# Token routing and scattering in two halves, with 80 expert tiles spread from round 2 on

## The edit

Routing is done in two halves of 32 token tiles. The first half's maxima, one-hots and counts stand inside the normalisation loop, its slots right behind it; each half has its own region of 40 tiles in xs_dram. GpSimd scatters the first half as soon as its slots are there, computes that half's expert numbers of the tiles (tile_ids, moved from VectorE), and then takes the second half in another order, the last 17 tiles first. The first score addition stands behind 44 scatters and both tile_ids. The finish of round 0 waits for both tile_ids. There are 80 expert tiles, in rounds 2 to 28, mostly three a round.

```diff
@@ -27,17 +27,20 @@
 E = 8
 F = 512
 FC = F // P
-FT = 72
+FT = 80
 FTL = FT
 NW1 = 3
 W1C = F + FC
 
 RW = D + 2
 NXS, NYS = 8, 4
-FILL = 12
+FILL = 10
 
 GT = 8
...
@@ -47,12 +50,12 @@
 NQ = 2 * NI
 NS = NBG * NQ
 
-FFN_AT = 7
-FFN = [0] * FFN_AT + [3] * 6 + [4, 3, 3] * 3 + [3, 4, 4, 4, 3, 3, 3]
+FFN_AT = 2
+FFN = [0] * FFN_AT + [3] * 6 + [3, 3, 3, 3, 2, 4, 3, 3] * 2 + [3, 3, 3, 3, 2]
 FFN += [0] * (NS - len(FFN))
 assert sum(FFN) == FT
 DVE_ADDS = 3
-SCATTERS = (18, 9, 9, 9, 9, 10)
+SCATTERS = (6, 6, 10, 10)
 PROJECT = {1: (0, 1), 3: (2, 3)}
 LAG = 2
 Q4 = P // 4
...
@@ -341,11 +346,15 @@
                 store_xn(g)
 
             def load_xs(k):
+                if k == FH:
+                    sp.wait_ge(scattered[2], 16 * (TAIL - TH))
                 if k >= NXS:
                     sp.wait_ge(y_out[(k - NXS) % NYS], 16 * ((k - NXS) // NYS + 1))
                 sp.dma_start(xs[:, k % NXS, :], xs_dram[k * P:(k + 1) * P, :]).then_inc(xs_in[k % NXS], 16)
 
             def load_w1(k):
+                if k == FH:
+                    sp.wait_ge(ids_ready, 2)
                 e = sp.value_load(ids[0:1, k:k + 1], min_val=0, max_val=E - 1)
                 if k >= NW1:
                     sp.wait_ge(h_ready, (k - NW1 + 1) * FC)
@@ -358,11 +367,12 @@
             sp.wait_ge(w1_ready, 2)
             sp.dma_start(w1_dram.rearrange("(e p) c -> p e c", p=P), W1s.rearrange("p (e c) -> p e c", c=W1C))\
                 .then_inc(w1_out, 16)
-            sp.wait_ge(route_ready, 2)
+            sp.wait_ge(ids_ready, 1)
             sp.wait_ge(w1_out, 16)
             for k in range(NW1):
                 load_w1(k)
-            sp.wait_ge(scattered, 16 * NT)
+            sp.wait_ge(scattered[0], 16 * TH)
+            sp.wait_ge(scattered[1], 16 * (NT - TAIL))
             for k in range(4):
                 load_xs(k)
             for i in range(NI):
...
@@ -446,7 +456,8 @@
             def scatter(t):
 
                 pool.indirect_dma_start(out=xs_dram, out_offset=bass.IndirectOffsetOnAxis(ap=slot[:, t:t + 1], axis=0),
-                                        in_=xhat[:, t, :], in_offset=None).then_inc(scattered, 16)
+                                        in_=xhat[:, t, :], in_offset=None)\
+                    .then_inc(scattered[0 if t < TH else 1 if t >= TAIL else 2], 16)
 
             def add_y(k):
 
@@ -461,26 +472,41 @@
                 pool.dma_start(fin_rows(outf, u), s_all[:, u * NF:(u + 1) * NF].rearrange("p (k d) -> p k d", d=D), accum_op=ALU.add)\
                     .then_inc(res_out, 16)
 
-            pool.wait_ge(route_ready, 1)
-            pool.wait_ge(xhat_ready, NG)
             def add_score(n):
 
                 pool.wait_ge(prod_ready, n + 1)
                 pool.dma_start(triple(n)[:, e_at(n), :], Bb[:, :], accum_op=ALU.add).then_inc(added, 16)
 
-            t = 0
+            def tile_ids(h):
+
+                ids_h = ids_f[:, h * FH:(h + 1) * FH]
+                own.step(pool, pool.tensor_scalar(ids_h, tile_no, ends[h][:, 0:1], None, ALU.is_ge))
+                for e in range(1, E - 1):
+                    own.step(pool, pool.tensor_scalar(passed, tile_no, ends[h][:, e:e + 1], None, ALU.is_ge))
+                    own.step(pool, pool.tensor_tensor(ids_h, ids_h, passed, ALU.add))
+                pool.tensor_copy(ids[:, h * FH:(h + 1) * FH], ids_h).then_inc(ids_ready, 1)
+
+            pool.wait_ge(route_ready, 1)
+            pool.wait_ge(xhat_ready, NG // 2)
+            for t in range(TH):
+                scatter(t)
+            tile_ids(0)
+            pool.wait_ge(route_ready, 2)
+            pool.wait_ge(xhat_ready, NG)
+            rest = itertools.chain(range(TAIL, NT), range(TH, TAIL))
             for step, count in enumerate(SCATTERS):
-                for _ in range(count):
+                for t in itertools.islice(rest, count):
                     scatter(t)
-                    t += 1
-                if step + 1 < len(SCATTERS):
-                    add_score(step + DVE_ADDS)
+                if step == 0:
+                    tile_ids(1)
+                elif step + 1 < len(SCATTERS):
+                    add_score(step - 1 + DVE_ADDS)
             for n in range(3):
                 pool.wait_ge(xn_out[n], 16 * ((NG + 2 - n) // 3))
 
             done = 0
             for n in range(NS):
-                if len(SCATTERS) - 1 <= n < NS - DVE_ADDS:
+                if len(SCATTERS) - 2 <= n < NS - DVE_ADDS:
                     add_score(n + DVE_ADDS)
                 upto = sum(FFN[:n + 1])
                 for k in range(done, upto if upto == FT else max(upto - LAG, done)):
@@ -516,9 +542,15 @@
                                          scale=rs2[:, s, k:k + 1])
                 ins.then_inc(xhat_ready, 1)
 
+            def exp_max(h):
+                act.wait_ge(mx_ready, h + 1)
+                act.activation(emx[:, h * TH:(h + 1) * TH], mx[:, h * TH:(h + 1) * TH], ACT.Exp, scale=-1.0).then_inc(emx_ready, 1)
+
             def group(g, s, first=False):
                 act.wait_ge(var2, g + 1)
                 act.activation(dev2[:, s, :], sq[:, s, :], ACT.Sqrt, bias=eps[:, 0:1]).then_inc(dev_2, 1)
+                if g == NG - 1:
+                    exp_max(0)
                 if not first:
                     second_norm(g - 1, (s - 1) % 3)
                     copy_scores(g - 1)
...
@@ -713,8 +744,27 @@
                                     start=True, stop=True)
                 ins.then_inc(sc_ps, 1)
 
+            def count_tokens(h):
+
+                first = slice(h * TH, (h + 1) * TH)
+                pe.wait_ge(oh_ready, h + 1)
+                for e in range(E):
+                    ins = pe.matmul(ahead_ps[0:TH, e:e + 1], ohb[:, first, e], onesb[:, 0:1], start=True, stop=True)
+                ins.then_inc(prefix_ps, 1)
+                pe.matmul(prefix[:, 0:TH * E], tri[:, :], ohb[:, first, :], start=True, stop=False)
+
+            def count_ahead(h):
+
+                pe.wait_ge(ahead_ready, h + 1)
+                pe.matmul(prefix[:, 0:TH * E], onesb[0:TH, :], ahead[:, 0:TH * E], start=False, stop=True)
+                pe.matmul(total_ps[:, 0:E], onesb[0:TH, :], ahead[:, TH * E:], start=True, stop=True).then_inc(prefix_ps, 1)
+
             for g in range(NG):
                 group(g, g % 3)
+                if g == NG - 3:
+                    count_tokens(0)
+                if g == NG - 2:
+                    count_ahead(0)
             def transpose_w(u):
 
                 e = u % E
@@ -835,15 +885,9 @@
             copied("xT", 0, 3)
             pe.wait_ge(sc_ready, NG)
 
-            pe.wait_ge(oh_ready, 1)
-            for e in range(E):
-                ins = pe.matmul(ahead_ps[0:NT, e:e + 1], ohb[:, :, e], onesb[:, 0:1], start=True, stop=True)
-            ins.then_inc(prefix_ps, 1)
-            pe.matmul(prefix, tri[:, :], ohb, start=True, stop=False)
-
-            pe.wait_ge(ahead_ready, 1)
-            pe.matmul(prefix, onesb[0:NT, :], ahead[:, 0:NT * E], start=False, stop=True)
-            pe.matmul(out_ps[:, 0:E], onesb[0:NT, :], ahead[:, NT * E:], start=True, stop=True).then_inc(prefix_ps, 1)
+            pe.wait_ge(route_ready, 1)
+            count_tokens(1)
+            count_ahead(1)
             for c in range(2):
                 for j in range(4):
                     if c or j >= 2:
@@ -854,7 +898,6 @@
             for u in range(E):
                 transpose_w(u)
 
-            pe.wait_ge(route_ready, 1)
             pe.wait_ge(wT_ready, E)
             for m in range(E * FC):
                 e, c = m // FC, m % FC
@@ -945,6 +988,51 @@
 
             dve.wait_ge(consts, 9)
 
+            def route_max(h):
+
+                of = slice(h * TH, (h + 1) * TH)
+                mx_h, best_h, eq_h = mx[:, of], best[:, of], eq[:, of, :]
+                dve.wait_ge(sc_ready, (h + 1) * NG // 2)
+                own.step(dve, dve.tensor_reduce(mx_h, scores[:, of, :], AX_X, ALU.max))
+                own.step(dve, dve.tensor_tensor(eq_h, scores[:, of, :], mx_h.unsqueeze(2).broadcast_to([P, TH, E]), ALU.is_ge))
+                own.step(dve, dve.tensor_tensor(eq_h, eq_h, rank.unsqueeze(1).broadcast_to([P, TH, E]), ALU.mult))
+                own.step(dve, dve.tensor_reduce(best_h, eq_h, AX_X, ALU.max))
+                own.step(dve, dve.tensor_tensor(ohb[:, of, :], eq_h, best_h.unsqueeze(2).broadcast_to([P, TH, E]), ALU.is_equal))
+                dve.sem_inc(mx_ready, 1)
+                dve.sem_inc(oh_ready, 1)
+
+            def route_ahead(h):
+
+                dve.wait_ge(prefix_ps, 2 * h + 1)
+                dve.tensor_tensor(ahead.rearrange("p (t e) -> p t e", e=E),
+                                  ahead_ps[0:TH, 0:E].unsqueeze(1).broadcast_to([TH, TH + 1, E]),
+                                  tri[0:TH, 0:TH + 1].unsqueeze(2).broadcast_to([TH, TH + 1, E]), ALU.mult)\
+                    .then_inc(ahead_ready, 1)
+
+            def route_slots(h):
+
+                of = slice(h * TH, (h + 1) * TH)
```

(101 more changed lines are left out.)

## The program it belongs to

```python
def _L0_attn_ref(x, w_qkvw, w_out):          # x: 32 x 256 x 128
    qkvw = x @ w_qkvw
    ...
    scores = q @ k.swapaxes(-2, -1) * scale  # heads against heads: 16 x 16, head dim 2
    attn = jax.nn.softmax(scores, axis=-1)
    o = (attn @ v).swapaxes(1, 2).reshape(B, S, dim)
    return o * w.reshape(B, S, dim) @ w_out

def _sublayer(xs, g, b, W1e, b1e, W2e, b2e):
    ...                                      # h: layer norm of xs, times g, plus b
    return xs + jax.nn.relu(h @ W1e.T + b1e) @ W2e.T + b2e

def _L0_ffn_ref(x, ...):                     # 8 experts, F = 512
    feats = x.reshape(-1, x.shape[-1])       # 8192 tokens x 128
    expert = jnp.argmax(feats @ centroids.T, axis=1)
    alpha = jax.nn.sigmoid(jnp.sum(feats * centroids[expert], axis=-1, keepdims=True))
    ...                                      # y: each token through its own expert
    out = alpha * y + (1.0 - alpha) * feats
    return out.reshape(x.shape)

xn = _layernorm(x, axis=-1)
s = _L0_attn_ref(xn, L0_attn_w_qkvw, L0_attn_w_out)
g = _silu(_L0_ffn_ref(xn, ...))
x = x + s * g
```

## Baseline

| | us |
|---|---|
| median of 3 runs (659.15 to 663.13) | 659.68 |
| the profiled execution's own time | 661.36 |
| its span | 659.6 |
| PE busy | 515.5 (78%) |
| DVE busy | 571.0 (87%) |
| ACT busy | 362.2 (55%) |
| POOL busy | 308.1 (47%) |
| mean granted TensorE clock | 0.897 |
| DVE L959, x_bg of the first background group, 50.57 to | 54.77 |
| DVE L1066 of round 0 (the first operation of finish) | 118.05 |
| DVE L1023 of round 1 (the second product) | 122.12 |
| DVE L1066 of rounds 1, 2 and 3 | 133.69, 149.45, 165.17 |
| the same of rounds 4 and 5 | 187.48 (idle 4.69 before it), 203.14 |
| the same of round 7 and round 8 | 234.44, 250.64 |

### One profiled run, no edit

The page is one execution under the profiler, slowest core; times in us unless marked ns, Lnnn a source line. Parts: engine busy times, 40 slices in busy tenths (PEclk is TensorE's granted clock), DMA queues, the critical chain, the costliest instruction groups (busy, mean ns, idle before and its releaser), DMA issues.

```text
span 659.6 us, 17885 instructions
## 1 busy us (share of the span) xinstructions
PE 515.5 (78%) x7131; PEld 407.9 (62%) x7132; DVE 571.0 (87%) x712; ACT 362.2 (55%) x866; POOL 308.1 (47%) x215
## 2 busy tenths in 40 slices
PE   2998868363665789897989899896989898998544
PEld 2998765141443467676767677775867677775224
DVE  6977999999879999989599989696499999499763
ACT  3875655333333467676656575756556665555360
POOL 3210785888880054444154454344145554446080
PEclk9998958777686799999999898988889998999877
DMA  9998627233449466766487766566277865765898
GB/s 248 342 396 271 230 75 211 70 86 85 97 105 208 103 137 138 141 134 138 104 200 144 151 125 129 123 135 137 65 151 149 171 133 116 141 136 99 253 189 136
DMA packets 89729, 102.24 MB, mean 155 GB/s; under 512 B 6513, under 2 KB 72625, under 8 KB 85809
## 3 DMA queue, kind: packets, MB, share of 16 engines
q0 software_dynamic: 23888, 47.34, 39.3%
q1 hardware_dynamic: 65664, 53.73, 27.9%
q10 hardware_dynamic: 96, 0.03, 0.0%
HBM read 46.39 MB, written 28.47 MB: 113 GB/s over the span
## 4 chain that ended last, share of the span: by engine, by line
PE 40%; DVE 36%; issue 10%; ACT 9%; DMA 4%; ACTq 0%; DVEq 0%
PE part_ps L784 12%; DVE EXY L1056 9%; PE bank L805 7%; PE bank L753 6%; PE bank L815 5%; DVE WW L1042 5%; DVE Bb L1023 5%; DVE EXY L1019 5%; PE bank L764 4%; DVE WW L1066 2%; DMA EXY<-in_L_attn_x 2%; DMA z_dram<-EXY 2%; ACT WW L612 2%; ACT x_bg L563 2%; PE bank L744 2%
## 5 line engine op out<-in xcount | busy, mean ns | idle before, releaser
L454 POOL DMA_INDIRECT z_dram<-XH x72 | 153.8, 2136 | 106.5 <-ACT XH L619 90.3
L784 PE MATMUL part_ps<-EXY,ident 32*32 32x384 f32 x4096 | 134.7, 570 | 58.6 <-DVE OO L1072 58.6
L1056 DVE TENSOR_TENSOR EXY<-EXY,VW 128x2048 f32<-128x2048 f32 x64 | 143.6, 2284 | 0.0
L784 PEld LDWEIGHTS part_ps<-EXY,ident 32*32 32x32 f32 x4096 | 75.7, 111 | 103.4 <-issue 82.4
L655 ACT ACTIVATE parts<-part_ps 128x1536 f32<-128x1536 f32 x32 | 46.4, 1451 | 141.2 <-PE part_ps L784 141.2
L448 POOL DMA_INDIRECT xs_dram<-XH,slot x64 | 99.3, 1552 | 50.5 <-DVE slot L996 31.3
L612 ACT ACTIVATE WW<-bank,WW 128x128 f32<-128x128 f32 x288 | 82.5, 379 | 27.0 <-PE bank L805 27.0
L469 POOL DMA_DIRECT2D EXY<-Bb x29 | 27.7, 955 | 136.1 <-DVE Bb L1023 136.1
L805 PE MATMUL bank<-WW 128*128 128x128 f32 x576 | 81.2, 285 | 11.4 <-ACT WW L612 9.7
L805 PEld LDWEIGHTS bank<-WW 128*128 128x128 f32 x576 | 73.4, 199 | 16.6 <-issue 14.2
L815 PE MATMUL bank<-WW 128*128 x576 | 83.2, 289 | 0.0
(11 more groups left out here) (131 smaller groups left out, 667.2 us busy)
## 6 DMA issues: line engine op xcount, KB each, us to landing
EXY<-Bb POOLq DMA_DIRECT2D x29, 1024.0 KB
WW<-w_dram SPq DMA_DIRECT2D x72, 258.0 KB, 2.8
xs_dram<-Bb POOLq DMA_DIRECT2D x6, 780.0 KB, 10.7
XH<-xs_dram SPq DMA_DIRECT2D x72, 65.0 KB, 2.5
EXY<-in_L_attn_x SPq DMA_DIRECT2D x8, 512.0 KB, 5.6
x_bg<-in_L_attn_x SPq DMA_DIRECT2D x8, 512.0 KB, 6.3
z_dram<-EXY SPq DMA_DIRECT2D x8, 512.0 KB, 7.7
out<-in_L_attn_x SPq DMA_DIRECT2D x8, 512.0 KB, 8.2
```

Of the source, the lines that this page charges most:

```text
L454: pool.indirect_dma_start(out=z_dram, in_=ysb[:, k % NYS, :], in_offset=None, out_offset=bass.IndirectOffsetOnAxis(ap=xs[:, k % NXS, D + 1 ...
L784: ins = pe.matmul(part_ps[cols, i, 0:3 * N], ident[rows, rows], triple(n)[rows, :, key * N:(key + 1) * N], start=(g == 0), stop=(g == H // ...
L1056: ins = dve.tensor_tensor(view(triple(n)[:, ev_at(n) + d, :]), view(triple(n)[:, e_at(n), :]), keys(VW[:, m, d, 0, p0:p0 + HP, :]), ALU.mult)
```

## A guess before measuring

VectorE was taken to set the pace in rounds 0 to 6 and to wait for TensorE from round 8 on (41.6 us); 659.7 + 25 of delay - 13 of net gain = 672 us, range 655 to 687 us in 8 cases of 10.

## Timing with the edit

Slower: a run takes 4.4% more time than it did.

The changed kernel takes 690.32 us (688.14 to 690.83) beside 661.04 us before it: a ratio of 1.0436, 95% interval 1.0391 to 1.048, so 29 us slower. The profiled spans are 689.1 and 659.6 us.

The account below looks back on a forecast made before the run.

Parts of the forecast that it names:

- a delay on VectorE's path of 25 us: Second product of round 1 near 147 us instead of 122.1 us, the 2 us of later first projections included.
- a return of 13 us in later rounds: Net gain of about 13 us: up to 20 us of the TensorE wait goes, some 6 us is given back.
- The first 32 scatters: GpSimd, slots ready near 55 us: 13 scatters at 1.3 us with gaps, 19 at 1.95 us, to about 108 us.
- the second routine of tile numbers: GpSimd, after the first routine and 6 scatters: near 134 us; the finish of round 0 waits for it.
- The last six scatters and the addition up to its effect: After the second routine near 134 us: six scatters and the addition's landing, second product of round 1 near 147 us.
- the seven fewer tiles in rounds 7 to 28: 65 tiles instead of 72 on TensorE: up to 20 us of VectorE's 41.6 us wait goes.
- the tiles in rounds 2 to 6: 15 tiles at TensorE's cost; round 4, where VectorE already waits 4.7 us, gives some 6 us back.
- Its price of a tile: TensorE, per expert tile: 2.3 us in its two large groups, some 2.9 us with the rest, an estimate.
- The tempting rival: From the experiments: eight more expert tiles on TensorE and their earlier place set the loss; 23.6 us more busy time.
- The forecast's strongest way to a faster kernel: GpSimd's early work at 1 us or less: stall under 5 us, rounds gain 17, near 648 us; over 1% faster 0.15.

## Looking back

### Why the prediction was wrong

The prediction forecast a slower kernel for the reason that the runs bear out, but gave 672 us where 690.32 us was measured, above its range of 655 to 687 us. Two terms of its sum were mis-sized: a delay on VectorE's path of 25 us, which measured 38.2 us, and a return of 13 us in later rounds, which measured 9 us. Lag means here how much later than before the change VectorE begins the finish of a round.

**The main cause was the order of GpSimd's queue.** The changed kernel puts 44 scatters and 28 small operations (two routines that compute the tiles' expert numbers) ahead of the first score addition, where 18 scatters stood. The addition is issued at 146.95 us instead of 109.06, and VectorE, which can't write its next product before, starts the second product of round 1 at 154.23 us instead of 122.12. The old kernel with its scatters alone put in another order, 44 ahead of that addition, took 686.15 us beside 660.2 us (ratio 1.0392): VectorE waits 28.56 us in one place. The other way round, the changed kernel with 28 scatters ahead of the addition, the tile numbers on VectorE and its 80 tiles from round 3 took 663.51 us (ratio 1.0047).

**The first 32 scatters were priced nearly right.** The first half's slots were forecast near 55 us and scatters at 1.3 us each while VectorE runs small operations, 1.95 us after. The first scatter ran at 56.81 us, successive ones started some 1.3 us apart up to 72.5 us and took 1.9 to 2.3 us beside most of VectorE's wide products, and the 32nd ended at 112.9 us; the forecast had 108.

**The step that failed is the size of VectorE's delay: 25 us forecast, 38.2 us measured.** Of the 13.2 us between them, 7.2 lie ahead of the second product of round 1, which came at 154.2 us and not near 147. The 32nd scatter was 4.9 us late. From there to the end of the second routine of tile numbers it took 25.1 us (112.9 to 138.1), where 26 us were forecast without a price for an operation; that this came out is partly luck, as the first routine took 11.5 us and the second 5.7. The last six scatters and the addition up to its effect took 16.2 us, not 13, and 7.3 us of that lie between the addition's issue and the product (146.95 to 154.23). The other 6.0 us are a step that the forecast left out, the next two additions: VectorE waits another 2.46 and 3.54 us for them. That ten scatters stand ahead of each where nine stood is at most a part of it. Ten and their addition took 17.6 and 18.2 us, nine took 17.9 to 18.8 us before the change, and both are longer than a round of 15.7 us. Before, the first addition had 6.3 us to spare, which took up the slips but for 1.73 us; now VectorE was already waiting at the first one.

With the two routines put on VectorE the kernel took 676.48 us (ratio 1.0218), with the first finish at 121.97 us instead of 138.16, so they were worth about 14 us of the loss.

**The return was over-sized: 13 us forecast, 9 us measured, and by another path than given.** The 9 us are the lag of 38.2 us at round 3 less that of 29.4 us at the end. The forecast let the seven fewer tiles in rounds 7 to 28 take up to 20 us from VectorE's wait for TensorE and gave 6 back for the tiles in rounds 2 to 6. Its price of a tile, 2.9 us, is not far off: with eight more tiles TensorE was busy for 23.6 us more, 2.95 us each, though a part of that is the lower mean clock (0.884 instead of 0.897). The early tiles cost some 4 us, an estimate from two traces: from round 3 to round 4 the lag fell by 4.0 us in the old kernel with 44 scatters ahead, which has no tile there, and rose by 0.3 us in the changed kernel. What did not come is the 20 us: VectorE's wait for TensorE in the later rounds fell only from 41.6 to 32.5 us.

The largest part came at the finish of round 26, where the wait fell from 8.63 to 1.31 us, as rounds 23 to 25 hold three tiles each instead of four; in the old kernel with 44 scatters ahead, its tiles unchanged, it was 7.61 us. At the finish of round 20 it fell from 13.73 to 9.89 us, with 239 matmuls instead of 257 ahead of it at granted clocks of 0.80 and 0.83; with the old tiles and 44 scatters ahead it fell to 10.52 us as well, with 257 matmuls at 0.94. At the finish of round 12 it rose from 6.96 to 10.03 us. The stretch before that finish holds 239 matmuls in both kernels; TensorE was busy 18.39 us with them at a granted clock of 0.92 before, and 21.38 us at 0.80 after. The old kernel with 44 scatters ahead, its tiles unchanged, shows the same 0.80 and a wait of 9.90 us, and the changed kernel without the first half's scatters, with the new tiles, 0.93 and 7.34 us. So the lost 3 us there go with the clock and not with the tiles; the forecast had no term for it.

```profile
299.50:322.23 22.73, 18.39 (x239) 14.80 (x240) 15.56 (x14) 15.12 (x38) 5.28 (x4) 0.92 0.44 89
340.65:366.42 25.77, 21.38 (x239) 18.18 (x240) 15.54 (x13) 15.12 (x38) 5.50 (x3) 0.80 0.40 78
```

These are the stretches from the finish of round 11 to that of round 12, before and after the change (us, busy us of PE, PEld, DVE, ACT and POOL, granted clock, DMA share, GB/s).

**The tempting rival, that the eight more tiles on TensorE make the loss, is refuted.** TensorE is busy 23.6 us longer, close to the 29 us lost. But a lag of 38.2 us is there by the finish of round 3, 72 tiles with 44 scatters ahead lose 26 us, and 80 tiles without the first half's scatters take 664.27 us (ratio 1.005). VectorE's waits for TensorE are 42.3 us in all, not more than the 49.1 us before.

**The forecast's strongest way to a faster kernel did not come.** It needed GpSimd's small operations and early scatters at 1 us or less throughout. Next to wide products of VectorE three of the small operations took 2.1 to 2.5 us, against 0.22 to 0.40 us once VectorE stood still.

What is open: why the granted clock was lower in the stretch before the finish of round 12, with the same matmuls in it and in the stretch ahead of it. The remaining 0.5% of the two versions near 664 us is not divided either. With 28 scatters ahead and the numbers on VectorE, the first finish comes 3.3 us later than before the change (121.35 against 118.05), and the waits for TensorE at rounds 4 and 12 are longer; what the eight more tiles add to that was not tried.

### What to carry to other kernels

Work that is moved forward in time lands in some queue, and what matters is which instruction of that queue frees the pacing engine: count everything ahead of the first one, at the durations seen beside the pacing engine's own operations. Bulk issues such as scatters belong between the short, urgent ones in portions that fit a round. Here neither nine nor ten fitted (17.6 to 18.8 us with their addition, against 15.7), and nine did little harm only because the first addition had 6.3 us to spare; with seven, no product waited after the first. When an extra load on an engine happens to be as large as the loss, take the lag round by round before blaming it.

### What the runs showed of the hardware

A small operation on GpSimd can take as long as the VectorE operation beside it. In the version without the first scatters, 14 operations on 128x40 elements took 6.6 us beside VectorE's small operations (56.11 to 62.71; scalings of 128x128 elements at 0.28 us each, then routing) and 20.9 us beside its wide products; the timeline of its GpSimd shows the second set:

```profile
83.42 0.39 POOL L484 TENSOR_SCALAR OO<-OO 128x40 f32<-128x40 f32 x1
83.89 2.09 POOL L485 TENSOR_TENSOR OO<-OO 128x40 f32<-128x40 f32 x1
86.08 4.42 POOL L484 TENSOR_SCALAR OO<-OO 128x40 f32<-128x40 f32 x1
90.59 2.20 POOL L485 TENSOR_TENSOR OO<-OO 128x40 f32<-128x40 f32 x1
```

The same instruction takes 0.39 us or 4.42 us, the latter close to two products of 2.28 us. The Trainium skill, SBUF — State Buffer, section "SBUF: two separate sides", describes a port pair that VectorE and GpSimd share as a lock held for a whole instruction, which a VectorE operation with two SBUF inputs takes too, against a GpSimd operation that reads SBUF. The trace agrees: a GpSimd operation of 0.27 us becomes one of 2.1 to 2.2 us beside tensor_tensor products of 2.28 us. The scatters behave much alike, at about 0.97 us beside small operations and at 1.9 us and more beside most wide ones, not all: the one at 71.25 us took 0.97 us beside a product that ran from 71.22 to 73.57.

The addition of 1,024 KB by DMA took 7.9 us from issue to landing in the median of the changed kernel's page, so VectorE waits for its landing too when it is issued late: 7.3 us from issue to the second product of round 1, in the changed kernel (146.95 to 154.23) as in the old one with 44 scatters ahead (143.78 to 151.10).

TensorE's granted clock sank where VectorE's wait left it idle. The changed kernel by windows, the wait of the first finish and the four rounds after it (us, busy us of each engine, granted clock, DMA share, GB/s):

```profile
118.05:138.16 20.11, 0.00 (x0) 0.00 (x0) 2.24 (x2) 0.00 (x0) 15.82 (x32) 0.53 0.21 59
138.16:165.88 27.72, 8.85 (x146) 5.06 (x146) 15.63 (x13) 5.22 (x8) 22.79 (x19) 0.62 0.41 99
165.88:184.08 18.20, 14.39 (x196) 10.36 (x197) 15.54 (x14) 8.48 (x24) 15.15 (x12) 0.78 0.52 119
184.08:203.39 19.31, 15.47 (x203) 11.44 (x200) 15.56 (x13) 10.91 (x30) 9.00 (x5) 0.82 0.89 180
203.39:226.01 22.62, 18.64 (x220) 15.32 (x221) 15.55 (x14) 12.89 (x31) 5.64 (x4) 0.77 0.45 89
```

TensorE ran no matmul in the first of these windows, and its clock was granted at 0.53 of full speed, near the lower of its two levels. VectorE's busy time in each round after it is 15.5 to 15.6 us whatever the round's length: everything beyond that is waiting.
